# Roots of the last layer norm: made a step sooner on GpSimd, and on ScalarE for the last four blocks

### What is the reference?

```python
logits = xt @ gate_w.T
top_scores, sel = jax.lax.top_k(softmax(logits), 2)
...
for e in range(NUM_EXPERTS):              # rows routed to e, weighed by their score
    h = silu(xe @ w1[e]) * (xe @ w3[e])
    out_routed = out_routed + jnp.where(m, h @ w2[e], 0.0)
...
x = _layernorm(x + ffn(x))                # (x - mean) / sqrt(var + 1e-5), 8192 rows of 128
```

### Which lines change?

`LATE`, the number of steps by which normalising and scattering follow a block's fetch, goes from 8 to 7. POOL waits for a batch's variances one step sooner in its own loop. For blocks 88 to 91 VectorE aggregates each block as it comes and adds no epsilon; ScalarE loads another table after its last block and makes the root of each as exp(-0.5 ln(var + eps)), and POOL makes none for them.

```diff
--- before.py
+++ after.py
@@ -44,7 +44,8 @@
 NOWHERE = 1 << 20
 RING3 = 16
 BATCH = 4
-LATE = 4 + BATCH
+LATE = 3 + BATCH
+ENDING = BLOCKS - BATCH
 PADS_SP, PADS_FIRST = 4, 11
 WORDS = -(-BLOCKS // BATCH)
 EPS_ATTN, EPS_OUT = 1e-6, 1e-5
@@ -265,6 +266,7 @@
         o_mv = sb("o_mv", [P, RING3, 2])
         o_ve = sb("o_ve", [P, RING3])
         o_rs = sb("o_rs", [P, RING3])
+        o_log = sb("o_log", [P, RING3])
         minus_half = sb("minus_half", [P, RING3])
         pad = sb("pad", [P, ROW])
         pad_at = sb("pad_at", [P, PAIRS], I32)
@@ -294,6 +296,7 @@
         s_hmm, s_silu, s_hid, s_hidt, s_hidT, s_omm, s_o = (
             sem("s_" + n) for n in ("hmm", "silu", "hid", "hidt", "hidT", "omm", "o"))
         s_ost, s_omv, s_ove, s_ors, s_on = (sem("s_" + n) for n in ("ost", "omv", "ove", "ors", "on"))
+        s_olog = sem("s_olog")
         s_back = sems("s_back", RING3)
 
         block = ctx.enter_context(nc.Block())
@@ -341,6 +344,10 @@
         def has(b, count=BLOCKS):
 
             return not isinstance(b, int) or 0 <= b < count
+
+        def roots_of(b):
+
+            return ENDING // BATCH + b - ENDING + 1
 
         def upto(b, count=BLOCKS):
 
@@ -545,8 +552,8 @@
 
             def body(t, r):
 
-                b, rb = t - 4, (r - 4) % RING3
-                if has(b) and batch_of(b, rb):
+                b, rb = t - 3, (r - 3) % RING3
+                if has(b, ENDING) and batch_of(b, rb):
                     first = rb - rb % BATCH
                     pool.wait_ge(s_ove, batches(b, rb))
                     pool.tensor_tensor(o_rs[:, first:rb + 1], o_ve[:, first:rb + 1], minus_half[:, first:rb + 1],
@@ -1025,6 +1032,11 @@
                     ins = dve.bn_aggr(o_mv[:, k], o_st[:, k])
                 ins.then_inc(s_omv, 1)
 
+            def moments_of_last(b, rb):
+
+                dve.wait_ge(s_ost, b + 1)
+                dve.bn_aggr(o_mv[:, rb], o_st[:, rb]).then_inc(s_omv, 1)
+
             def block_variances(b, rb):
 
                 first = rb - rb % BATCH
@@ -1033,7 +1045,7 @@
 
             def normal(b, rb):
 
-                dve.wait_ge(s_ors, b // BATCH + 1)
+                dve.wait_ge(s_ors, b // BATCH + 1 if b < ENDING else roots_of(b))
                 dve.tensor_scalar(xs[:, rb, D:2 * D], xs[:, rb, D:2 * D], o_mv[:, rb, 0:1], o_rs[:, rb:rb + 1],
                                   ALU.subtract, ALU.mult).then_inc(s_on, 1)
 
@@ -1047,7 +1059,9 @@
                 b, rb = t - 3, (r - 3) % RING3
                 if has(b):
                     moments(b, rb)
-                    if batch_of(b, rb):
+                    if b >= ENDING:
+                        moments_of_last(b, rb)
+                    elif batch_of(b, rb):
                         moments_of_batch(b, rb)
                         block_variances(b, rb)
                 b, rb = t - LATE, (r - LATE) % RING3
@@ -1312,6 +1326,14 @@
 
             over_blocks(body, BLOCKS + 2)
 
+            act.preload_act_table_set(EXP_LN)
+            for b in range(ENDING, BLOCKS):
+                rb = b % RING3
+                act.wait_ge(s_omv, roots_of(b))
+                act.activation(o_log[:, rb:rb + 1], o_mv[:, rb, 1:2], ACT.Ln, bias=eps_out).then_inc(s_olog, 1)
+                act.wait_ge(s_olog, b - ENDING + 1)
+                act.activation(o_rs[:, rb:rb + 1], o_log[:, rb:rb + 1], ACT.Exp, scale=-0.5).then_inc(s_ors, 1)
+
         @block.tensor
         def _(pe):
             ones3 = ones[0:3, :]
```

### Where does the old version spend its time?

How to read it: one execution, slowest core, us unless ns; L and a number is a source line. 1 busy time by engine, 2 the same in 40 slices (tenths; PEclk the granted TensorE clock), 3 DMA queues, 4 the chain that set the end, 5 groups by cost and what they waited for, 6 DMA issues and landing times.

```text
span 485.8 us, 11005 instructions
## 1 busy us (share of the span) xinstructions
PE 421.6 (87%) x2710; PEld 342.3 (70%) x2710; DVE 360.7 (74%) x1591; ACT 328.2 (68%) x822; POOL 258.0 (53%) x261
## 2 busy tenths in 40 slices
PE   2677988989999999999899874989999999999920
PEld 0345767778788888887786532867988898888910
DVE  5276677799999999989869840567888888888850
ACT  1355489999999999997699501656666676667610
POOL 2013233334565576566575750055777777777772
PEclk9798999999999999999899887899999999999975
DMA  5421002110222221102111263444433343444200
GB/s 177 166 71 60 22 7 75 51 45 3 87 89 89 72 82 48 54 33 78 44 68 55 101 209 104 118 140 135 107 105 113 108 117 109 122 117 107 71 0 0
DMA packets 28949, 40.80 MB, mean 84 GB/s; under 512 B 5402, under 2 KB 21542, under 8 KB 28762
## 3 DMA queue, kind: packets, MB, share of 16 engines
q1 hardware_dynamic: 21866, 26.43, 19.1%
q0 software_dynamic: 6016, 12.74, 7.5%
q10 hardware_dynamic: 1008, 0.93, 0.6%
HBM read 23.50 MB, written 18.41 MB: 86 GB/s over the span
## 4 chain that ended last, share of the span: by engine, by line
PE 56%; ACT 10%; issue 7%; SPq 6%; DVE 3%; POOL 3%; DMA 1%; POOLq 0%; DVEq 0%; ACTq 0%
PE ps_kv L1625 7%; PE ps_kv L1626 7%; PE ps_y L1329 5%; PE ps_kv L1434 3%; PE ps_t L1326 3%; PE ps_y L1635 3%; PE ps_z L1329 2%; PE ps_q L1329 2%; PE ps_z L1450 2%; PE ps_t L1618 2%; PE ps_y L1636 2%; PE ps_q L1636 2%; PE ps_q L1635 2%; PE ps_s L1642 2%; PE ps_z L1642 2%
## 5 line engine op out<-in xcount | busy, mean ns | idle before, releaser
L557 POOL DMA_INDIRECT out<-xs x92 | 92.7, 1008 | 46.3 <-DVE xs L1037 27.8
L488 POOL TENSOR_TENSOR pv<-kv,prob 128x512 f32<-128x512 f32 x48 | 50.8, 1084 | 106.3 <-DVE prob L740 106.3
L1305 ACT ACTIVATE silu<-ps_kv,xs 128x128 f32<-128x128 f32 x184 | 57.6, 364 | 45.7 <-PE ps_kv L1626 45.7
L1005 DVE SCALAR_TENSOR_TENSOR hid<-ps_kv,xs,silu 128x128 f32<-128x128 f32 x184 | 55.8, 345 | 18.4 <-ACT silu L1305 18.4
L1625 PE MATMUL ps_kv<-wall,xsT 128*128 x184 | 57.7, 396 | 0.6 <-issue 0.2
L1626 PE MATMUL ps_kv<-wall,xsT 128*128 x184 | 56.1, 387 | 0.0
L477 POOL DMA_INDIRECT queue_dram<-x1g,slot x36 | 36.6, 1017 | 9.6 <-issue 9.3
L1626 PEld LDWEIGHTS ps_kv<-wall,xsT 128*128 128x128 f32 x184 | 35.7, 195 | 5.2
L1298 ACT ACTIVATE xsT<-ps_t 128x128 f32<-128x128 f32 x92 | 25.0, 272 | 20.3 <-PE ps_t L1618 20.1
L1037 DVE TENSOR_SCALAR xs<-xs,o_mv,o_rs 128x128 f32<-128x128 f32 x92 | 31.7, 348 | 8.3 <-POOL o_rs L552 7.8
L552 POOL TENSOR_TENSOR o_rs<-o_ve,minus_half 128x4 f32<-128x4 f32 x23 | 24.4, 1059 | 25.0 <-DVE o_ve L1032 24.9
(11 more groups left out here) (196 smaller groups left out, 1118.6 us busy)
## 6 DMA issues: line engine op xcount, KB each, us to landing
xs<-queue_dram SPq DMA_DIRECT2D x92, 130.0 KB, 2.2
x_both<-in_L_attn_input_feature SPq DMA_DIRECT2D x31, 256.0 KB, 2.9
queue_dram<-pad SPq DMA_DIRECT2D x22, 130.0 KB, 2.0
wall<-in_experts SPq DMA_DIRECT2D x1, 1728.0 KB, 10.9
out<-xs POOLq DMA_INDIRECT x92, 2.4
queue_dram<-x1g,slot POOLq DMA_INDIRECT x64, 2.9
queue_dram<-pad ACTq DMA_DIRECT2D x7, 130.0 KB, 3.1
packed<-in_packed SPq DMA_DIRECT2D x1, 674.5 KB, 3.9
```

The source lines that it names most:

```text
L488: ins = pool.tensor_tensor(pv[:, j].rearrange("p g (h d) -> p g h d", h=HEADS), kv[:, G * rg + j:G * rg + j + G, 1].rearrange("p g (h d) - ...
L557: pool.indirect_dma_start(out_rows, bass.IndirectOffsetOnAxis(ap=xs[:, rb, WHERE:WHERE + 1].bitcast(U32), axis=0), xs[:, rb, D:2 * D], Non ...
L1005: ins = dve.scalar_tensor_tensor(hid[:, q, k], ps_h[q][:, 2 * k + 1], xs[:, rb, SCORE + k:SCORE + k + 1], silu[:, q, k], ALU.mult, ALU.mult)
L1305: ins = act.activation(silu[:, q, k], ps_h[q][:, 2 * k], ACT.Silu, scale=xs[:, rb, SCORE + k:SCORE + k + 1])
```

### How fast was the old version?

| | before |
|---|---|
| time, median of 3 (lowest to highest) | 485.59 us (484.2 to 486.65) |
| the profiled execution: time, span | 487.67 us, 485.8 us |
| PE, DVE busy | 421.6 us (87%), 360.7 us (74%) |
| ACT, POOL busy | 328.2 us (68%), 258.0 us (53%) |
| the 92 scatters to the output on POOL | 92.7 us, mean 1008 ns |
| the 23 roots on POOL | 24.4 us, mean 1059 ns |

### Faster or slower?

Change in run time: -0.57%.

The kernel with the change takes 484.61 us (median of 22 runs), against 486.95 us for the kernel before in the same comparison. The ratio is 0.9943, with a 95% interval of 0.9919 to 0.9968: 0.57% less, or about 2.8 us (1.6 to 3.9). It is the ratio of the fast runs, one run of the changed kernel having been slow, and so not quite the quotient of the two medians (0.9952). The profiled execution has a span of 483.3 us.

The account below looks back on a forecast made before the run. TensorE was taken to bound the block stage and POOL's queue the end. With the last scatter starting near 474.3 instead of 476.06, about 1.8 us less, the forecast was 483.8 us, range 482.2 to 485.5.

Parts of the forecast that it names:

- No gain in the middle of the block stage: Middle of the block stage: moving POOL's and VectorE's work sooner gains nothing, since TensorE fixes the period.
- The gain is in the tail, by a shorter queue on POOL: Tail: POOL's queue sets the end, so the last scatter starts near 474.3 against 476.06, about 1.8 us less.
- The last root taken out, priced at 1.24 us: Tail: POOL loses the last root of 1.06 us and its gap of 0.18 us, together 1.24 us.
- Block 84's scatter 0.75 us sooner: Tail: normalised in the step of block 88's statistics, block 84 is scattered near 465.3 instead of 466.05.
- The sum of 1.8 us: Tail: block 84's scatter near 465.3 plus seven more, 9.0 us, against a last start at 476.06.
- Within 0.5% the likeliest: Whole kernel: time within 0.5% of before, chance 0.67; faster by over 0.5% 0.27, slower by over 0.5% 0.06.
- ScalarE's roots off the path: Tail: ScalarE's four roots, even if the first came at 468, would precede block 88's scatter near 470.4.
- The root late in every batch, as the way to the other side: Block stage: POOL's root comes late, VectorE waits about 0.15 us in each of 22 batches, 3.3 us lost, near 487.

### Why was the prediction right, and where its sum was off?

**The cause.** The change makes the kernel 0.57% faster (interval 0.32% to 0.81%), about 2.8 us, because POOL, whose queue of scatters is the last thing to end, reaches the last batches' scatters sooner and has one root less among them. Of the 3.00 us that the trace shows between the last matmul and the last scatter, 1.96 us come from LATE and 1.04 us from the roots on ScalarE. In the kernel before, POOL waited 0.92 us for block 82's rows and spent 0.98 us on their scatter between the variances of blocks 84 to 87 and their root, which started 1.90 us after them; in the kernel after it starts 0.08 us after them, because block 82 has been scattered by then. With LATE and the step of POOL's roots changed alone the interval fell from 10.22 to 8.26 us and the time by 1.3 us (0.3 to 2.2). With the ScalarE roots alone it fell to 9.18 us and the time by 1.0 us (0.0 to 2.0). With the whole change it is 7.22 us.

**No gain in the middle of the block stage: right.** The prediction said that TensorE sets the period there. A batch of four blocks took 6.83 us before and 6.83 us after, and TensorE was busy 19.93 of 20 us in both. VectorE's wait for roots fell there from 4.7 us in all to 0.7 and changed nothing. One reading behind this was wrong: the prediction had the root asked for before the scatter that waits 0.91 us for its rows. The root still follows that scatter in the kernel after (wait 0.84 us, scatter at 454.05, root at 455.17); both moved a step sooner, which puts the scatter ahead of the variances.

**The gain is in the tail, by a shorter queue on POOL: right.** In the kernel after, the scatters of blocks 84 to 91 start 1.28 to 1.31 us apart, with POOL idle no longer than 0.31 us between them. Block 84's rows were normalised by 463.46 and scattered only from 464.54: they waited for POOL, not POOL for them.

**The last root taken out, priced at 1.24 us: right in kind, a little large, and not what the sum used.** It measured 1.04 us, in both pairs of kernels. The price counted the root's 1.06 us and the 0.18 us behind it, but not the 0.30 us that POOL is idle between two scatters, which come in their place. The sum itself replaced the 10.01 us from block 84's scatter to block 91's by seven scatters of 1.28 us, 8.96 us, and so took 1.05 us for the root; the kernel after has 9.01 us.

**Block 84's scatter 0.75 us sooner: the term that failed.** Against the last matmul it came 2.00 us sooner. The prediction had it start 0.75 to 0.9 us after VectorE had normalised the block, as from an idle POOL, in the step of block 88's statistics; but the row read for those statistics, ending at 463.93, was block 89's, and POOL was not idle. Counted back from the last (block 91's at 466.20, then 465.06, 463.65), block 88's statistics start at 462.25. With the right row VectorE is ready early, and POOL's queue is what binds. An estimate made afterwards, from the rows of the kernel before and the gaps of the kernel after: root 461.55 to 462.61, block 83's scatter 0.2 us later at 462.8, block 84's 1.35 us behind it at 464.15, and seven more at 1.28 us give 473.1, 2.95 us less than before. The trace has 3.00.

**The predicted 483.8 us against the measured 484.61 us: partly luck.** The sum of 1.8 us was 1.2 us too small in the tail. It was taken from 485.59 us, the median of three runs of the kernel before, where 22 runs gave 486.95. The first error put the predicted time too high, the second 1.36 us too low, and they partly cancelled.

**Within 0.5% the likeliest: on the wrong side by a little.** The measured 0.57% lies just over that bound and its interval spans it (by the two medians it is 0.48%). A sum of 3 us instead of 1.8 would have forecast over 0.5%.

**ScalarE's roots off the path: right.** The first began 1.32 us after ScalarE's last block, and one more table load of 1.28 us moved the last scatter from 7.22 to 7.30 us after the last matmul and left the time as it was (ratio to before 0.9939, against 0.9943). The Trainium skill, page "ScalarE: Activation LUTs", section "What ACT_TABLE_LOAD costs", gives about 1283 ns for the load, as this trace has it (1283 ns), and about 1380 ns more for a drain. No such drain shows here: the load starts 0.02 us after ScalarE's instruction before it has ended, and the logarithm 0.02 us after the load, so 1.28 us is the price in this trace.

**The root late in every batch, as the way to the other side: did not come, but a late root is costly.** It was feared that POOL, asked for the root a step sooner, would come late in every batch. The reverse holds: since VectorE normalises a step sooner, asking POOL a step sooner is what keeps the root on time, with the same scatters ahead of it as before. With the rest of the change and POOL's request left at its old step, behind one scatter more, the kernel took 508.69 us, 24 us more: VectorE waited 40.9 us in all for roots, and a batch took 8.04 us instead of 6.83.

### What carries over to other kernels?

When one engine drains a queue at the end, write down its order, from the last values that it waits for onwards. An instruction there costs nearly its whole time (here 1.04 us for a root of 1.06), and one that waits delays what stands behind it by its wait and its own time (here 0.92 and 0.98 us). Number the rows by counting back from the last before one is taken for a given block. When the consumer of a batched value moves a step sooner, the request for the value has to move with it, or it falls behind more of the maker's other work: here that one line was worth 24 us.

### What did the runs show that was not expected?

- The chain that ended last can name a path with slack: it led through ScalarE's table load and roots, and 1.28 us added there moved the last scatter by 0.08 us. Equal gaps of 0.30 us between an engine's instructions are the better sign that its own queue binds.
- VectorE lost 1.95 us per batch to the late root, and PE lost 1.21 us of it (8.04 against 6.83): a slack of about 0.7 us per batch, where about 1.2 had been expected.
- The two parts of the change add exactly in the tail (1.96 and 1.04 us, each with or without the other), while the times of whole runs could only bound them to about 1 us either way. They are read from one profiled execution of each of the four kernels.
